# Cross-interaction tower in fp32: fourteen split tiles, h_b's products first, x copied over h_a, groups interleaved over partitions

## The chip, the cores and the metric

One program on one NeuronCore of a Trainium2 chip. The metric is the device time of one execution in microseconds (us). TensorE (PE in the profile) multiplies, VectorE (DVE), ScalarE (ACT) and GpSimd (POOL) do elementwise work, and SyncE (SP) issues most of the DMAs.

## The reference, cut to what matters

```python
e = jnp.stack([tbl_f[ids[:, f]] for f in range(32)], axis=1)       # 1024 x 32 x 64, in fp32

def cin(inputs, Ws, bs):                                            # two layers, 128 outputs each
    x0 = h = inputs
    for i in range(2):
        z = jnp.einsum('bhd,bmd->bhmd', h, x0).reshape(batch, H * M, dim)
        out = jax.nn.relu(jnp.einsum('bcd,oc->bod', z, Ws[i]) + bs[i][None, :, None])
        if i == 0: h = out[:, :64, :]; finals.append(out[:, 64:, :])
        else: finals.append(out)
    return jnp.sum(jnp.concatenate(finals, axis=1), axis=-1)        # 1024 x 192

h = jnp.concatenate([cin(e, ...), dense_ctx], axis=1)               # 208 features
y = relu(relu(h @ W_top1 + b_top1) @ W_top2 + b_top2) @ W_top3
```

Layer 0 needs all products of two of the 32 fields, layer 1 all products of 64 hidden rows with the 32 fields.

## The kernel before

The batch is worked through in 64 chunks of 16 samples; 16 samples times 64 elements are the 1024 columns (COLS) of every tile. A product tile has 128 partitions: 4 groups of 32 fields, each group multiplied by the fields rotated by another shift. `gather` (POOL) fetches the embedding rows into `gath`; `store` (SP) writes them to DRAM twice, one copy behind the other, so that a rotation is a plain read at an offset; `load_x4`, `load_front` and `load_back` (SP) bring x, the shifts 0 to 3 (`front`, double buffered) and the shifts 4 to 7 (`back`).

Two tiles make a unit. Chunk c has two units of layer 0 (l0 0 and l0 1, x times front) and eight of layer 1: a0 to a3 and b0 to b3, which are h_a and h_b (the hidden rows in PSUM in two arrangements) times front (numbers 0 and 1) and back (2 and 3). DVE makes each unit with one multiplication of 2048 elements a partition (`product`, L478), and TensorE sums units into `acc0` (layer 0) or `acc1` (layer 1).

A tile goes to TensorE in one of two ways (`use`). A whole tile is fp32 as it is. A split tile is rounded by ACT into a high part (`high_part`, L692), the remainder is formed by a subtraction (`low_part`, on POOL at L319 for b0, b1, b2 and l0 1, on DVE at L510 for a2, l0 0 and one tile of a3), and three faster multiplications are done: high with the weights' high and low parts, low with the high part. `POOL_LOWS` and `DVE_LOWS` say which units are split and by whom; 13 tiles of 20 are. The buffer rings are `cut` (3), `high` and `low` (3) and `whole` (4).

Every engine runs the same loop over c, in an order written out by hand, and semaphores tie them together. In step c:

- DVE (L551): b0, a0, b1, a1, the layer-1 sums of chunk c-1 (`sums1`, L520), b2, b3, a2, a3, then l0 0 of chunk c+2, the a2 subtraction, l0 1 of chunk c+2, the squares' subtraction (`low_squares`, L515), the a3 subtraction, the l0 0 subtraction.
- POOL (L331): subtractions of b0; row numbers (`rows`, L293); subtractions of b1 and b2; the gather of chunk c+3; a wait for DVE's l0 0 subtraction (L340); the l0 1 subtraction.
- ACT: high b0, `relu_out1` of chunk c-1 (L741, acc1 into `relu1`), high b1, `square`, high b2, four of the sixteen layer-0 sums (`sums0`, L730), high a2, `spread_b` (acc0 to h_b, L711), high a3, high l0 0, `spread_a` (acc0 to h_a, L721), high l0 1, the other twelve sums.
- TensorE: layer 1 of chunk c (`layer1`, units in the order of `L1`), then layer 0 of chunk c+2 (`layer0`), which waits until the sums of chunk c+1 have freed acc0.

In the first 61 steps all of this is there; in the last two there is no layer 0. Then follow the three dense layers.

Of the kernel before, what the change touches and what calls it, by code (L numbers as in the profile page):

```python
# [6 lines left out]
FIELDS, DIM, BATCH, OUTS = 32, 64, 1024, 128  # L7
HID = OUTS // 2
GROUPS = 128 // FIELDS
CHUNK = 16  # L10
# [21 lines left out]
SUMS_EARLY = 4  # L32
# [3 lines left out]
FIRST += [(h, u) for h in range(HALVES0) for u in L1[:4]]  # L36
FIRST_FRONT = len(FIRST)
FIRST += [(h, u) for h in range(HALVES0) for u in L1[4:]]
# [4 lines left out]
PARTS = 3  # L43
BANK = 512
# [6 lines left out]
def dlrm_tower(nc, ids, table_base, tables, dense, w0_im, w0_mi, w0_sq, b0, w1_whole, w1_cut, b1,  # L51
# [5 lines left out]
    with ctx:  # L57
# [22 lines left out]
        high_one = sb("high_one", [128, 1, COLS], f32r)  # L80
        low_one = sb("low_one", [128, 1, COLS], f32r)
        relu1 = sb("relu1", [OUTS, COLS])
        squares = relu1[0:FIELDS, :]
        squares_parts = sb("squares_parts", [3 * FIELDS, COLS], f32r)
        w0_sq_sb = sb("w0_sq_sb", [FIELDS, OUTS])
# [16 lines left out]
        assert FULL0 + STAGED <= PAIR * COLS // OUTS  # L102
# [21 lines left out]
        first_squares_made = sem("first_squares_made")  # L124
# [24 lines left out]
        squares_low_made = sem("squares_low_made")  # L149
        unit_used = sem("unit_used")  # L150
        acc0_free = sem("acc0_free")
        acc1_free = sem("acc1_free")
        summed1 = sem("summed1")
        h_a_ready = sem("h_a_ready")
        h_b_ready = sem("h_b_ready")
        top_ready = sem("top_ready")
# [28 lines left out]
        for k in range(1, CHUNKS):  # L185
            order += [(k, u) for u in L1]
            order += [(k + 2, u) for u in L0] if k + 2 < CHUNKS else []
        pairs = [x for x in order if x[1] != "squares"]
# [3 lines left out]
        split_units = [x for x in pairs if x[1] in SPLIT]  # L192
        dve_lows = [x for x in pairs if x[1] in DVE_LOWS]
# [9 lines left out]
        def place(units, n, c, unit):  # L203
            k = number(c) if isinstance(c[0], int) else 8 + c[1]
            at = units.index((k, unit))
            return at % n, (k - units[at - n][0], units[at - n][1]) if at >= n else None

# [22 lines left out]
        def parts(c, unit):  # L230
# [3 lines left out]
            _, last = place(single_units, 1, c, unit)  # L234
            return high_one, low_one, last
# [43 lines left out]
        def first_shifts(g, lo, hi, h):  # L279
            src = twice((0, 0))[GROUPS * lo + g + 1:GROUPS * lo + g + 1 + FIELDS, half(h)]  # L280
            return bass.AP(src.tensor, src.offset, [[COLS, FIELDS], [GROUPS * COLS, hi - lo], [1, HALF]])

# [3 lines left out]
        def _(pool):  # L286
# [9 lines left out]
            def gather(c):  # L296
                p = c[1]
                if not is_first(c):
# [3 lines left out]
                    else:  # L302
                        pool.wait_ge(stored[p], (c[0] + p - 1) * (16 * GROUPS))
                pool.wait_ge(rows_ready, number(c) + 1)
# [565 lines left out]
```

## Time and profile before

| | us |
|---|---|
| median of 3 runs | 2034.13 |
| lowest, highest | 2033.67, 2034.53 |
| the profiled execution | 2033.31 |
| its span (first to last instruction) | 2031.5 |
| DVE busy | 1950.3 (96%) |
| ACT busy | 1704.3 (84%) |
| POOL busy | 1671.5 (82%) |

The granted TensorE clock is 0.998 of full speed over the span. The busy share of the DMA engines is 0.79 in the steady part, at 167 GB/s. A busy time tells how long instructions were on an engine; an instruction that is held by something else after it has started counts as busy too, so durations of equal instructions have to be compared. Instructions of one engine overlap a little, so the pitch from one start to the next start, and not the duration, is what adds up.

### The profile page before, as it was taken

Reading aid. Unit: us, or ns where it says so; the run is one execution under the profiler, and the core shown is the slowest. Engines: PE = TensorE matmul, PEld = TensorE weight load, DVE = VectorE, ACT = ScalarE, POOL = GpSimd, SP = SyncE. Lnnn points to the kernel's source line nnn. Section 1 sums busy time; section 2 is a strip of 40 time slices with the busy share of each in tenths; the row PEclk is TensorE's granted clock in tenths of the full one; section 3 lists DMA queues with packets and bytes.
Section 4 is the critical chain, followed back from the end, with each engine's and each line's share of the span. In section 5 each row is a group of like instructions: output and inputs, shape, how many; then the busy total and the mean of one; then the engine's idle time right before and its main releaser. Section 6 shows DMA issues by size and latency. Waiting matters only on the chain.

```text
span 2031.5 us, 28187 instructions
## 1 busy us (share of the span) xinstructions
PE 2009.6 (99%) x6984; PEld 1311.1 (65%) x6984; DVE 1950.3 (96%) x977; ACT 1704.3 (84%) x3095; POOL 1671.5 (82%) x828
## 2 busy tenths in 40 slices
PE   7899999999999999999999999999999999999999
PEld 3566666666666666666666666666666666666664
DVE  4899999999999999999999999999999999999991
ACT  4789888888888888888888888888888888888872
POOL 2688988988988988988988988988988988988850
PEclk9999999999999999999999999999999999999999
DMA  8977877877877877777777777777777778778740
GB/s 191 193 162 161 177 167 159 177 168 159 174 167 162 174 165 164 173 164 166 172 166 165 171 165 166 171 166 166 169 167 167 170 166 168 168 165 170 168 93 0
DMA packets 122274, 330.19 MB, mean 163 GB/s; under 512 B 25873, under 2 KB 42417, under 8 KB 122258
## 3 DMA queue, kind: packets, MB, share of 16 engines
q1 hardware_dynamic: 111986, 318.43, 73.2%
q0 software_dynamic: 8192, 8.40, 2.2%
q10 hardware_dynamic: 2080, 3.17, 0.6%
q8 instruction: 7, 0.11, 0.0%
q14 instruction: 9, 0.07, 0.0%
HBM read 313.12 MB, written 16.78 MB: 162 GB/s over the span
## 4 chain that ended last, share of the span: by engine, by line
PE 94%; DMA 2%; ACT 1%; issue 1%; POOL 1%; SPq 1%; DVE 1%; DVEq 0%; ACTq 0%; POOLq 0%
PE acc L597 93%; DMA x_twice<-gath 1%; PE h_a L672 1%; PE acc L672 1%; PE h_b L672 1%; POOL low L319 0%; ACT acc L730 0%; POOL gath L307 0%; DVE whole L478 0%; ACT h_b L711 0%; DMA gath<-in_tables,rows_sb 0%; ACT high L692 0%; SPq L400 0%; ACT h_a L721 0%; SPq L366 0%
## 5 line engine op out<-in xcount | busy, mean ns | idle before, releaser
L319 POOL TENSOR_TENSOR low<-cut,high 128x1024 fp32r<-128x1024 f32 x504 | 1194.0, 2402 | 240.3 <-PE acc L597 98.0
L692 ACT ACTIVATE high<-cut 128x2048 fp32r<-128x2048 f32 x378 | 725.4, 1919 | 148.9 <-DVE cut L478 140.3
L597 PE MATMUL acc<-whole,w_sb 128*128 128x512 f32 x1764 | 797.5, 592 | 0.0
L597 PE MATMUL acc<-high,w_high 128*128 128x512 f32 x1512 | 552.9, 447 | 5.0 <-ACT h_a L721 2.5
L597 PEld LDWEIGHTS acc<-whole,w_sb 128*128 128x128 f32 x1764 | 333.3, 189 | 321.7 <-issue 302.0
L307 POOL DMA_INDIRECT gath<-in_tables,rows_sb x256 | 469.2, 1833 | 69.9 <-issue 62.1
L597 PE MATMUL acc<-high,w_low 128*128 128x512 f32 x1512 | 468.2, 391 | 0.0
L597 PE MATMUL acc<-low,w_high 128*128 128x512 f32 x1512 | 405.8, 390 | 3.5 <-POOL low L319 2.8
L597 PEld LDWEIGHTS acc<-high,w_high 128*128 128x128 f32 x1512 | 279.9, 188 | 164.4 <-issue 115.4
L597 PEld LDWEIGHTS acc<-low,w_high 128*128 128x128 f32 x1512 | 284.1, 188 | 64.9 <-POOL low L319 4.0
L597 PEld LDWEIGHTS acc<-high,w_low 128*128 128x128 f32 x1512 | 284.2, 188 | 63.2
L478 DVE TENSOR_TENSOR cut<-x,front 128x2048 f32<-128x2048 f32 x126 | 319.5, 2537 | 5.2 <-DMA front<-x_twice 4.6
L510 DVE TENSOR_TENSOR low<-cut,high 128x2048 fp32r<-128x2048 f32 x126 | 289.3, 2296 | 0.1
L478 DVE TENSOR_TENSOR cut<-h_b,front 128x2048 f32<-128x2048 f32 x126 | 287.6, 2282 | 0.0
L478 DVE TENSOR_TENSOR whole<-h_a,front 128x2048 f32<-128x2048 f32 x126 | 287.3, 2280 | 0.0
L730 ACT ACTIVATE acc<-acc,b_sb 64x64 f32<-64x64 f32 x1024 | 281.5, 275 | 1.6
L711 ACT ACTIVATE h_b<-acc,b_sb 32x1024 f32<-32x1024 f32 x252 | 270.3, 1073 | 3.9
L730 ACT ACTIVATION_READ_ACCUMULATOR acc<-acc,b_sb (+1 forms) x1024 | 210.5, 206 | 0.0
L700 ACT ACTIVATE relu<-x 32x1024 f32<-32x1024 f32 x63 | 66.8, 1061 | 103.8 <-DVE feats L520 93.7
L478 DVE TENSOR_TENSOR cut<-h_b,back 128x2048 f32<-128x2048 f32 x63 | 143.6, 2280 | 0.0
L478 DVE TENSOR_TENSOR cut<-h_a,back 128x2048 f32<-128x2048 f32 x63 | 143.6, 2280 | 0.0
L478 DVE TENSOR_TENSOR whole<-h_b,back 128x2048 f32<-128x2048 f32 x63 | 143.6, 2280 | 0.0
(62 smaller groups left out, 1179.0 us busy)
## 6 DMA issues: line engine op xcount, KB each, us to landing
front<-x_twice SPq DMA_DIRECT2D x504, 256.0 KB, 6.0
back<-x_twice SPq DMA_DIRECT2D x252, 512.0 KB, 8.6
x<-x_twice SPq DMA_DIRECT2D x252, 128.0 KB, 2.6
x_twice<-gath SPq DMA_DIRECT2D x256, 64.0 KB, 1.6
gath<-in_tables,rows_sb POOLq DMA_INDIRECT x256, 7.2
back<-x_twice SPq DMA_DIRECT2D x8, 256.0 KB, 12.7
front<-x_twice SPq DMA_DIRECT2D x8, 128.0 KB, 5.9
front<-x_twice ACTq DMA_DIRECT2D x8, 128.0 KB, 7.7
```

The source lines that it names most:

```text
L307: pool.indirect_dma_start(gath[p][:, j * DIM:(j + 1) * DIM], None, tables, bass.IndirectOffsetOnAxis(ap=rows_sb[p][:, j:j + 1], axis=0),). ...
L319: op = pool.tensor_tensor(l[:, e, :], made(c, unit)[:, e, :], h[:, e, :].bitcast(f32), ALU.subtract)
L478: dve.tensor_tensor(made(c, unit)[:, :, :], a, b, ALU.mult).then_inc(unit_made, 1)
L510: dve.tensor_tensor(l[:, 0:n, :], made(c, unit)[:, 0:n, :], h[:, 0:n, :].bitcast(f32), ALU.subtract).then_inc(dve_low_made, 1)
L597: last = pe.matmul(acc[:, cols], w, x[:, cols], start=start, stop=stop)
L672: last = pe.matmul(acc_top[n % TOPS][0:m, :], w, x, start=i == 0, stop=i == len(operands) - 1)
L692: act.activation(h[:, 0:n, :], made(c, unit)[:, 0:n, :], ACT.Copy).then_inc(high_made, 1)
L700: act.activation(squares, x4[0:FIELDS, :], ACT.Square)
L711: last = act.activation(h_b[g * FIELDS:(g + 1) * FIELDS, :], acc0[lo:lo + FIELDS, :], ACT.Relu, bias=b0_sb[lo:lo + FIELDS, 0:1])
L730: last = act.activation(cols, cols, ACT.Relu, bias=b0_sb[0:FEATS0, 0:1], accum_out=feats0[0:FEATS0, bass.ds(number(c) * CHUNK + b, 1)])
```

## The change

- a1's first tile becomes a split tile (14 instead of 13), its subtraction done by DVE; there are now two buffers for single split tiles.
- DVE makes b0, b1, (sums1), b2, b3, a0, a1, a2, a3; then the a2 and a1 subtractions, l0 0, l0 1, the a3 subtraction, the l0 0 subtraction. TensorE takes the units as b0, b3, b1, a0, b2, a1, a2, a3.
- ACT copies x over h_a (`lift`) once a3 is made, and l0 0 and l0 1 read that copy in PSUM. `spread_a` now comes behind l0 1, last in ACT's step, and layer 0 of TensorE waits for it.
- `relu_out1` stands first in ACT's step and works in place in acc1; sums1 reads acc1, and TensorE's next layer 1 waits for sums1 (summed1). The layer-0 sums run in two halves of eight, behind `spread_b` and behind high a3.
- The squares are taken from `gath` (128 x 256), their subtraction moves from DVE to POOL, between `rows` and b1's subtraction, and twelve DMAs of SP bring the three parts into `squares_parts` each chunk.
- The groups are interleaved over the partitions (partition 4 f + g holds field f of group g) and group g takes shifts 4 g + u + 1 instead of 4 u + g + 1, so that a partition's successive shifts are neighbouring rows in DRAM.

```diff
@@ tables
-L1 = [("b", 0), ("a", 0), ("b", 1), ("a", 1), ("b", 2), ("b", 3), ("a", 2), ("a", 3)]
+L1 = [("b", 0), ("b", 1), ("b", 2), ("b", 3), ("a", 0), ("a", 1), ("a", 2), ("a", 3)]
+L1_USES = [("b", 0), ("b", 3), ("b", 1), ("a", 0), ("b", 2), ("a", 1), ("a", 2), ("a", 3)]
-DVE_LOWS = {("a", 2): 2, ("a", 3): 1, ("l0", 0): 2}
+DVE_LOWS = {("a", 1): 1, ("a", 2): 2, ("a", 3): 1, ("l0", 0): 2}
@@ gpsimd
+            def low_squares(c):
+                pool.wait_ge(squares_made, number(c))
+                pool.tensor_tensor(squares_low[:, :], squares_full[:, :], squares_high[:, :].bitcast(f32),
+                                   ALU.subtract).then_inc(squares_low_made, 1)
...
                 if exists(after(ahead(c))):
                     rows(after(ahead(c)))
+                if exists(ahead(c)):
+                    low_squares(ahead(c))
                 low_part(c, ("b", 1))
                 low_part(c, ("b", 2))
@@ sync
-                    s = GROUPS * lo + g + 1
-                    src = x[s:s + FIELDS, :]
-                    rows = bass.AP(src.tensor, src.offset, [[COLS, FIELDS], [GROUPS * COLS, hi - lo], [1, COLS]])
-                    sp.dma_start(to[g * FIELDS:(g + 1) * FIELDS, :, :], rows).then_inc(done, 16)
+                    src = x[SPAN * g + lo + 1:SPAN * g + lo + 1 + FIELDS, :]
+                    rows = bass.AP(src.tensor, src.offset, [[COLS, FIELDS], [COLS, hi - lo], [1, COLS]])
+                    sp.dma_start(to[g::GROUPS, :, :], rows).then_inc(done, 16)
...
+            def move_squares(c):
+                sp.wait_ge(squares_low_made, number(c))
+                if not is_one(c):
+                    sp.wait_ge(unit_used, count(order, c, "squares", 1))
+                w = PER_GROUP * DIM
+                for n, part in enumerate((squares_high, squares_high, squares_low)):
+                    for g in range(GROUPS):
+                        sp.dma_start(squares_parts[n * FIELDS:(n + 1) * FIELDS, g * w:(g + 1) * w].bitcast(f32),
+                                     part[g * FIELDS:(g + 1) * FIELDS, :].bitcast(f32)).then_inc(squares_in, 16)
...
                     load_front(ahead(c), 0)
                     sp.wait_ge(unit_made, count(pairs, c, ("a", 1)))
                     load_front(ahead(c), 1)
+                    move_squares(ahead(c))
@@ vector
-                x = x4 if kind == "l0" else h_a if kind == "a" else h_b
+                x = h_b if kind == "b" else h_a if kind == "a" or is_lifted(c) else x4
...
             def sums1(c):
-                dve.wait_ge(acc1_free, number(c) + 1)
+                dve.wait_ge(relu1_made, number(c) + 1)
@@ tensor
             def layer0(c):
                 pe.wait_ge(acc0_free, number(c))
+                if not is_one(c):
+                    pe.wait_ge(h_a_ready, number(c) - 1)
                 use(c, ("l0", 0), acc0, start=True)
-                pe.wait_ge(squares_low_made, number(c))
+                pe.wait_ge(squares_in, number(c) * (16 * SQUARE_MOVES))
...
             def layer1(c):
-                pe.wait_ge(acc1_free, number(c))
-                for unit in L1:
+                pe.wait_ge(summed1, number(c))
+                for unit in L1_USES:
@@ scalar
+            def lift(c):
+                act.wait_ge(x4_in, number(c) * (16 * GROUPS))
+                act.wait_ge(unit_made, count(pairs, c, ("a", 3), back=2))
+                act.activation(h_a[:, :], x4[:, :], ACT.Copy).then_inc(lifted, 1)
...
             def step(c):
+                relu_out1(before(c))
                 high_part(c, ("b", 0))
-                relu_out1(before(c))
+                if exists(ahead(c)):
+                    square(ahead(c))
                 high_part(c, ("b", 1))
-                if exists(ahead(c)):
-                    act.wait_ge(summed1, number(c))
-                    square(ahead(c))
                 high_part(c, ("b", 2))
                 if exists(after(c)):
-                    sums0(after(c), 0, SUMS_EARLY)
+                    spread_b(after(c))
+                    sums0(after(c), 0, CHUNK // 2)
                 high_part(c, ("a", 2))
+                if exists(ahead(c)):
+                    lift(ahead(c))
+                high_part(c, ("a", 1))
+                high_part(c, ("a", 3))
                 if exists(after(c)):
-                    spread_b(after(c))
-                high_part(c, ("a", 3))
+                    sums0(after(c), CHUNK // 2, CHUNK)
                 if exists(ahead(c)):
                     high_part(ahead(c), ("l0", 0))
+                    high_part(ahead(c), ("l0", 1))
                 if exists(after(c)):
                     spread_a(after(c))
```

On DVE, the end of a step in the kernel before: a2's product, a3's, then the layer-0 part (x times front) and the subtractions; the names read out<-in.

```order
L478 TENSOR_TENSOR cut<-h_a,back 128x2048
L478 TENSOR_TENSOR whole<-h_a,back 128x2048
L478 TENSOR_TENSOR cut<-x,front 128x2048
L510 TENSOR_TENSOR low<-cut,high 128x2048
L478 TENSOR_TENSOR cut<-x,front 128x2048
L515 TENSOR_TENSOR squares_parts<-relu,squares_parts 32x1024
L510 TENSOR_TENSOR low_one<-whole,high_one 128x1024
L510 TENSOR_TENSOR low<-cut,high 128x2048
```

The same place in the changed kernel.

```order
L530 TENSOR_TENSOR cut<-h_a,back 128x2048
L530 TENSOR_TENSOR whole<-h_a,back 128x2048
L562 TENSOR_TENSOR low<-cut,high 128x2048
L562 TENSOR_TENSOR low_one<-whole,high_one 128x1024
L530 TENSOR_TENSOR cut<-h_a,front 128x2048 x2
L562 TENSOR_TENSOR low_one<-whole,high_one 128x1024
L562 TENSOR_TENSOR low<-cut,high 128x2048
```

Behind a3's product now comes a2's subtraction instead of l0 0's product; the layer-0 products read h_a, a1's subtraction is new and the squares' is gone.

On POOL, the first step of the loop before, from the l0 1 subtraction of chunk 2 and b0's (four tiles) to the gather.

```order
L319 TENSOR_TENSOR low<-cut,high 128x1024 x4
L293 TENSOR_TENSOR rows_sb<-ids_sb,base_sb 128x4
L319 TENSOR_TENSOR low<-cut,high 128x1024 x4
L307 DMA gath<-in_tables,rows_sb 128x64 x4
L319 TENSOR_TENSOR low<-cut,high 128x1024 x2
```

The same in the changed kernel.

```order
L346 TENSOR_TENSOR low<-cut,high 128x1024 x4
L316 TENSOR_TENSOR rows_sb<-ids_sb,base_sb 128x4
L354 TENSOR_TENSOR squares_low<-squares_full,squares_high 128x256
L346 TENSOR_TENSOR low<-cut,high 128x1024 x4
L334 DMA gath<-in_tables,rows_sb 128x64 x4
L346 TENSOR_TENSOR low<-cut,high 128x1024 x2
```

The squares' subtraction now stands between the row numbers and the four tiles of b1 and b2.

## Rows read from the trace of the kernel before

**Rows 1.** The page, busy times of the engines over the span.
```profile
PE 2009.6 (99%) x6984; PEld 1311.1 (65%) x6984; DVE 1950.3 (96%) x977; ACT 1704.3 (84%) x3095; POOL 1671.5 (82%) x828
```
**Rows 2.** Timeline of DVE, one step: start, duration, engine, line, out<-in.
```profile
1000.58 1.21 DVE L520 TENSOR_REDUCE feats<-relu 128x1024 f32 x1
...
1010.50 2.80 DVE L478 TENSOR_TENSOR cut<-x,front 128x2048 f32<-128x2048 f32 x1
1013.22 2.28 DVE L510 TENSOR_TENSOR low<-cut,high 128x2048 fp32r<-128x2048 f32 x1
1015.42 2.28 DVE L478 TENSOR_TENSOR cut<-x,front 128x2048 f32<-128x2048 f32 x1
1017.73 1.22 DVE L515 TENSOR_TENSOR squares_parts<-relu,squares_parts 32x1024 fp32r<-32x1024 f32 x1
1018.98 1.23 DVE L510 TENSOR_TENSOR low_one<-whole,high_one 128x1024 fp32r<-128x1024 f32 x1
1020.12 2.28 DVE L510 TENSOR_TENSOR low<-cut,high 128x2048 fp32r<-128x2048 f32 x1
1022.33 2.28 DVE L478 TENSOR_TENSOR cut<-h_b,front 128x2048 f32<-128x2048 f32 x1
...
1031.12 1.21 DVE L520 TENSOR_REDUCE feats<-relu 128x1024 f32 x1
```
**Rows 3.** Timeline of POOL in the same step (in brackets: idle before, and who ended it).
```profile
1001.56 0.20 POOL L293 TENSOR_TENSOR rows_sb<-ids_sb,base_sb 128x4 int32<-128x4 int32 x1
1001.71 9.44 POOL L319 TENSOR_TENSOR low<-cut,high 128x1024 fp32r<-128x1024 f32 x4
1011.30 2.83 POOL L307 DMA_INDIRECT gath<-in_tables,rows_sb  x1
...
1022.66 9.51 POOL L319 TENSOR_TENSOR low<-cut,high 128x1024 fp32r<-128x1024 f32 x4 [2.88 <-DVE low L510]
```
**Rows 4.** Timelines, early step: POOL's four tiles, and DVE's first x product beside them.
```profile
85.48 9.42 POOL L319 TENSOR_TENSOR low<-cut,high 128x1024 fp32r<-128x1024 f32 x4
...
93.69 3.37 DVE L478 TENSOR_TENSOR cut<-x,front 128x2048 f32<-128x2048 f32 x1
```
**Rows 5.** Timeline, step before last: POOL's six tiles, and DVE's a2 subtraction beside them.
```profile
1943.73 14.18 POOL L319 TENSOR_TENSOR low<-cut,high 128x1024 fp32r<-128x1024 f32 x6 [0.28 <-ACT high L692]
...
1957.26 2.80 DVE L510 TENSOR_TENSOR low<-cut,high 128x2048 fp32r<-128x2048 f32 x1
```
**Rows 6.** Timeline of PE: a whole pair, split groups, a3's tiles, l0 0.
```profile
1016.06 3.59 PE L597 MATMUL acc<-whole,w_sb 128*128 128x512 f32 x8
...
1019.96 0.62 PE L597 MATMUL acc<-high,w_low 128*128 128x512 f32 x2
...
1022.23 0.62 PE L597 MATMUL acc<-high_one,w_high 128*128 128x512 f32 x2
...
1023.14 1.88 PE L597 MATMUL acc<-whole,w_sb 128*128 128x512 f32 x4
...
1026.06 0.62 PE L597 MATMUL acc<-high,w_low 128*128 128x512 f32 x2
```
**Rows 7.** Timeline of ACT: spread_b, the last layer-0 sum, high b0.
```profile
1010.36 4.33 ACT L711 ACTIVATE h_b<-acc,b_sb 32x1024 f32<-32x1024 f32 x4
...
1024.94 0.30 ACT L730 ACTIVATE acc<-acc,b_sb 64x64 f32<-64x64 f32 x1
...
1025.23 1.95 ACT L692 ACTIVATE high<-cut 128x2048 fp32r<-128x2048 f32 x1
```
**Rows 8.** Timeline, last step: ACT's relu of layer 1, and PE behind it.
```profile
1972.43 1.11 ACT L741 ACTIVATE relu<-acc,b_sb 128x1024 f32<-128x1024 f32 x1 [2.18 <-PE acc L597]
...
1973.59 0.73 PE L597 MATMUL acc<-high,w_high 128*128 128x512 f32 x2 [1.20 <-ACT relu L741]
```
**Rows 9.** The page's DMA issues: KB each, median us to landing.
```profile
front<-x_twice SPq DMA_DIRECT2D x504, 256.0 KB, 6.0
```
**Rows 10.** The page's costliest groups: busy, mean ns | idle before, and who ended it.
```profile
L478 DVE TENSOR_TENSOR cut<-x,front 128x2048 f32<-128x2048 f32 x126 | 319.5, 2537 | 5.2 <-DMA front<-x_twice 4.6
```

More of the change, by code:

```diff
@@ L9 @@
 GROUPS = 128 // FIELDS
+SPAN = FIELDS // 2 // GROUPS
 CHUNK = 16
@@ L43 @@
 PARTS = 3
+SINGLES = 2
+SQUARE_MOVES = 3 * GROUPS
 BANK = 512
@@ L185, in dlrm_tower @@
         for k in range(1, CHUNKS):
-            order += [(k, u) for u in L1]
+            order += [(k, u) for u in L1_USES]
             order += [(k + 2, u) for u in L0] if k + 2 < CHUNKS else []
-        pairs = [x for x in order if x[1] != "squares"]
+        pairs = [(n, u) for n in (1, 2) for u in L0 if u != "squares"]
+        for k in range(1, CHUNKS):
+            pairs += [(k, u) for u in L1]
+            pairs += [(k + 2, u) for u in L0 if u != "squares"] if k + 2 < CHUNKS else []
         whole_units = [x for x in pairs if SPLIT.get(x[1]) != PAIR]
@@ L191, in dlrm_tower @@
         single_units = [x for x in pairs if SPLIT.get(x[1]) == 1]
-        split_units = [x for x in pairs if x[1] in SPLIT]
-        dve_lows = [x for x in pairs if x[1] in DVE_LOWS]
+        high_order = [u for u in L1 if u in SPLIT and u not in (("a", 1), ("a", 2), ("a", 3))]
+        high_order += [("a", 2), ("a", 1), ("a", 3)]
+        split_units = [x for x in pairs if x[0] in (1, 2) and x[1][0] == "l0"]
+        for k in range(1, CHUNKS):
+            split_units += [(k, u) for u in high_order]
+            split_units += [x for x in pairs if x[0] == k + 2 and x[1][0] == "l0"]
+        dve_lows = [(n, ("l0", 0)) for n in (1, 2)]
+        for k in range(1, CHUNKS):
+            dve_lows += [(k, ("a", 2)), (k, ("a", 1)), (k, ("a", 3))]
+            dve_lows += [(k + 2, ("l0", 0))] if k + 2 < CHUNKS else []
         pool_lows = [x for x in pairs if x[1] in POOL_LOWS]
@@ L233, in parts @@
                 return high[r], low[r], last
-            _, last = place(single_units, 1, c, unit)
-            return high_one, low_one, last
+            r, last = place(single_units, SINGLES, c, unit)
+            return high_one[r], low_one[r], last
         def cut_weights(unit):
@@ L386, in _ @@
                 for g in range(GROUPS):
-                    rows = slice(g * FIELDS, (g + 1) * FIELDS)
-                    sp.dma_start(front[0][rows, 0:PAIR, half(h)], first_shifts(g, 0, PAIR, h))\
+                    sp.dma_start(front[0][g::GROUPS, 0:PAIR, half(h)], first_shifts(g, 0, PAIR, h))\
                         .then_inc(first_front0_in[h], 16)
+                if h == 0:
+                    sp.wait_ge(first_squared, 1)
+                    w = PER_GROUP * DIM
+                    for g in range(GROUPS):
+                        sp.dma_start(squares[:, g * w:(g + 1) * w], squares_full[g * FIELDS:(g + 1) * FIELDS, :])\
+                            .then_inc(first_squares_in, 16)
             store((0, 1))
@@ L590, in first_squares @@
             def first_squares(h):
-                pe.wait_ge(first_squares_made, h + 1)
-                pe.matmul(acc0[:, half(h)], w0_sq_sb[:, :], squares[:, half(h)], start=False, stop=False)
+                pe.wait_ge(first_squares_in, 16 * GROUPS)
+                pe.matmul(acc0[:, half(h)], w0_sq_sb, squares[:, half(h)], start=False, stop=False)
             def banks(acc, w, x, start=False, stop=False):
@@ L694, in square @@
             def square(c):
[L695 to L701 removed]
+                p = c[1]
+                act.wait_ge(gathered[p], (c[0] + 1) * (16 * PER_GROUP))
+                if not is_one(c):
+                    act.wait_ge(squares_in, (number(c) - 1) * (16 * SQUARE_MOVES))
+                act.activation(squares_full[:, :], gath[p][:, :], ACT.Square)
+                act.activation(squares_high[:, :], gath[p][:, :], ACT.Square).then_inc(squares_made, 1)
             def spread_b(c):
@@ L717, in spread_a @@
                     act.wait_ge(first_made, first(1, ("a", 3)))
+                elif exists(after(c)):
+                    act.wait_ge(unit_made, count(pairs, after(c), ("l0", 1)))
                 else:
@@ L831 @@
     i = np.arange(FIELDS)
+    p = np.arange(128)
     order = np.r_[HID:OUTS, 0:HID]
```

141 lines of the change are left out of this document (65 added, 76 removed).

## The prediction, made before the changed kernel ran

> **What bounds the kernel now.** I read the busy times first, then one step on each engine. PE is busy 99% of the span and DVE 96% [rows 1], which alone would say that TensorE is the bound. The timelines say otherwise. One step takes 30.54 us (sums1 to sums1, 1000.58 to 1031.12 [rows 2]).
>
> TensorE's own work in a step, by pitches: a group of two fp32r multiplications takes 0.454 (five from 1019.96 to 1022.23), a pair of whole tiles 3.45 (1016.06 to 1019.96, less one group), one whole tile half of that, 1.72 [rows 6]. Before: six split pairs at 6 groups (16.35), three whole pairs (10.35), a3 (1.72 and three groups, 3.09), the squares (about one group, 0.47): 30.26. The step has 0.28 more, and it is where PE goes from a3 to l0 0: from 1023.14 to 1026.06 stand 1.72 and two groups, 2.63, and 0.29 of waiting, just as ACT ends the last layer-0 sum (1024.94 plus 0.30) that frees acc0 [rows 6, 7]. So PE has a little slack.
>
> DVE has no idle, but one instruction is too long. The first x product takes 2.80 where the second, of the same form, takes 2.28 [rows 2]. POOL's four tiles run from 1001.71 to 1011.15 [rows 3]. The x product started at 1010.50, and ended at 1013.30, 2.15 after POOL's end. In an early step it starts 1.21 before POOL's end (94.90) and takes 3.37, so it ends 2.16 after it [rows 4]. In a step without layer 0 the a2 subtraction stands at this place: it starts 0.65 before POOL's end (1957.91), takes 2.80 and ends 2.15 after it [rows 5]. So a DVE instruction with two SBUF operands doesn't run beside POOL's subtraction: it is held until POOL's instruction is done, whatever it computes. The products that read h_a or h_b, in PSUM, are not held (eight between 1022.33 and 1041.04 at a pitch of 2.20, from four products in 1022.33 to 1031.12 [rows 2], with POOL busy beside them [rows 3]).
>
> POOL in turn waits for DVE: its next four tiles start at 1022.66, 0.26 after the end (1022.40) of the l0 0 subtraction [rows 2, 3]. That closes a loop. From DVE's l0 0 subtraction: 0.26, four tiles 9.45 (pitch 2.36 each), row numbers 0.15, four tiles 9.44, together 19.30 on POOL; then DVE from POOL's end to the end of the next l0 0 subtraction, 1011.15 to 1022.40, 11.25. The sum is 30.55, the step. **The bound is this loop between POOL and DVE**, with DVE alone at about 30.0 (0.52 of holding off) and PE at 30.26 close below. This is the Trainium skill's rule too (SBUF — State Buffer, SBUF: two separate sides): VectorE, with two SBUF inputs, and a GpSimd instruction exclude each other for a whole instruction; what it would let happen otherwise is the third rival.
>
> **The change, part by part.** Zero is the end of the l0 0 subtraction, and E the end of POOL's last tile of b2.
>
> POOL's part of the loop: the same eight tiles and row numbers, 19.30, and the squares' subtraction, 128 x 256. No row has it. From below it is a quarter of a tile, 0.59; from above a tile's slope put on the row numbers' pitch (0.15 plus 252/1020 of 2.21) is 0.70, and with the duration of the row numbers on top 0.9 [rows 3]. I take 0.70, since a fixed part shows in the row numbers. E is at 20.0.
>
> DVE reaches the a2 subtraction after eight products and sums1: 8 x 2.198 + 1.13, less 0.07 of overlap, 18.65. That is the place where rows 5 show the very instruction being held. POOL's last tile began at 17.6, so DVE is held for 1.35, more than the 0.65 of before. After E: the a2 subtraction 2.07 to the next start, a1's 1.14, l0 0 2.20, l0 1 2.20 (both read PSUM now, and are not held), a3's 1.14, l0 0's 2.28: 11.03. The squares' 1.25 and the longer 2.31 are gone, a1's 1.14 has come [rows 2]. So the loop is 20.0 + 11.03 = **31.03**, 0.49 more than 30.54. What DVE saves lies mostly before the hold, where it is waiting anyway: without it DVE would need 18.72 + 11.09 = 29.8.
>
> TensorE: one whole tile becomes split in another unit: two whole pairs (6.90) and two singles (6.18) for three pairs and one single, 29.9 instead of 30.26. Saved in full, this would be 0.36 a step, but PE waits for POOL: b0's low parts are ready at 0.26 + 9.45 and reach it at about 9.9. PE would like them at 7.1 + 1.8 = 8.9, and stands there about 1.0 a step.
>
> ACT: gains a tile of rounding (1.0), the copy of x (1.1), loses most of the squares; it was busy 1704 [rows 1] or 26.6 a step and comes to 27.6, below 31. Its order matters once: high b2 from 7.8 (b2 is made at 7.7), 1.9, spread_b 4.35, eight sums at 0.29, high a2 1.9 [rows 7] end at 18.6, 1.4 before E. So nothing, but if that margin were gone each 0.1 would cost 6 us in all.
>
> spread_a as ACT's last item ends at about 31.8, and PE wants layer 0 at 32.1. Nothing, with 0.3 of cover; PE's 1.0 of waiting lies behind it.
>
> The relu first: 0.2 after PE's last multiplication of layer 1 (at about 1.1), 1.1 for the relu, 1.95 for high b0 [rows 7, 8]: b0's high part is there at about 4.3, and POOL comes to b0 at 5.0. Covered by 0.6. sums1 before PE's layer 1: sums1 ends at 5.6, PE starts layer 1 at 7.1. Nothing.
>
> SP and the DMAs: twelve more issues stand ahead of the back loads, which leave at 19 now. Even at 0.5 an issue (my guess) these leave before 25, and they are due only at b2 of the next step, 36.5. The second front load is issued behind a1 (14.4) and is due at l0 1 (25.3), against 6.0 to landing [rows 9]. Nothing, with some 4 of margin. The interleaving changes which partitions a DMA writes; no row shows such a DMA, so its price is between nothing and what the fourth rival has: if landing took 11 instead of 6 the margin would be gone.
>
> Start and end: DVE's two squares' subtractions in the start go (2.5) and the start waits 4.6 for front loads [rows 10], which may shrink or grow: -4, between -7 and +1. In the last step, b0's rounding now waits for the relu, and POOL's two tiles for that: relu, 1.95, 0.26, 4.72 and a handover against the 1.8 that PE has to do meanwhile cost some 3 us of PE once: +3.
>
> Sum: 61 steps x 0.49 = +29.9, start -4, end +3: +29. Against the profiled execution, 2033.3, that is 2062; the median before is 0.8 above the profiled execution, which I leave within the range. With 0.59 or 0.9 for the squares it is 2055 or 2074.
>
> **The rivals.**
>
> *The hold doesn't decide* (a2's subtraction slips in beside or ahead of b2's last tile). Then DVE needs 29.8, PE 29.9, and the next loop counts: PE's last multiplication, 0.2, relu 1.05, high b0 1.95, 0.2, two tiles 4.72, 0.1: 8.2, where PE has layer 0 (5.9) and b0's high groups (1.8), 7.75, to do. PE waits 0.4 a step: 30.3, 61 x -0.25 = -15, about 2017. It decides as soon as POOL is done before DVE's a2 subtraction, that is if POOL's chain were 1.35 shorter. Against it: rows 4 and 5 end at the same 2.15 after POOL, whatever the overlap.
>
> *PE alone is the bound*, as 99% busy would say. 61 x (29.9 - 30.54) = -39, 1995. It needs the relu loop to hide as well.
>
> *DVE gets in between two tiles.* The page named above says that the holder has it for one instruction. In the sum this changes nothing, because DVE arrives 1.0 behind the start of the last tile; had POOL been later by 1.1 (b0's rounding late behind the relu), DVE would go first, and the step fall to the relu loop's 30.3, 2017. I count it with the first rival.
>
> *ACT is late at a2.* ACT's chain from b2's product to high a2 ends 1.4 before E. If it took 2 us more and ended at 20.5, DVE would go on 0.5 later still, the step would be 31.5 and the time 2033 + 61 x 1.0 - 1 = 2093. A front load that lands late costs the same. For it: ACT's step is fuller by 1.0. Against it: the margins of 1.4 and 4, and durations on ACT that hardly vary.
>
> *It comes out even.* If the squares' subtraction were as short as the row numbers (a pitch of 0.15), the step would be 30.5, and the time 2030 to 2035. The row numbers have 4 elements a partition and the squares 256, which speaks against it.
>
> **How the numbers follow.** Forecast 0.62, 2062 (2052 to 2075). The relu loop, with the order on POOL and DVE turned, 0.15 at 2017. PE alone 0.05 at 1995. ACT or a DMA late 0.12 at 2075 to 2095. Even 0.06. The range from 2030 to 2092 leaves out the faster cases, 0.20. Measurements of this kernel can tell 0.2% (4 us) from no change: faster 0.20, within 0.2% 0.06, slower 0.74.
>
> **What would show it.** In the profile after: a step of 31.0 from sums1 to sums1; the a2 subtraction at 3.5 instead of 2.28, ending 2.15 after POOL's fourth tile, and both l0 products at 2.28; POOL's squares' subtraction at 0.6 to 0.8; PE waiting about 1 us a step for POOL's b0; no idle of DVE at the l0 products. It is wrong if a2's subtraction has 2.28, if the squares' subtraction is near 0.2, or if DVE waits for ACT or a DMA.

## The result, and the profile after

| us | before | after |
|---|---|---|
| median (4 runs each) | 2034.20 | 2059.14 |
| lowest to highest | 2033.67 to 2034.53 | 2058.12 to 2059.79 |
| span of the profiled execution | 2031.5 | 2058.0 |

The ratio is 1.0122, with a 95% interval of 1.0105 to 1.0140: 25 us slower. 2062 was forecast, within 2030 to 2092.

The busy times from the page of the changed kernel, to compare with [rows 1]:

```profile
PE 1995.6 (97%) x7110; PEld 1336.3 (65%) x7110; DVE 1977.7 (96%) x976; ACT 1732.2 (84%) x3219; POOL 1598.3 (78%) x891
```

PE and POOL are busy less. DVE is busy more, although it has less to do. One step of DVE (timeline: start, duration, engine, line, out<-in), to compare with [rows 2]:

```profile
997.93 2.28 DVE L562 TENSOR_TENSOR low<-cut,high 128x2048 fp32r<-128x2048 f32 x1
1000.13 4.47 DVE L530 TENSOR_TENSOR cut<-h_b,front 128x2048 f32<-128x2048 f32 x2
1004.53 1.20 DVE L567 TENSOR_REDUCE feats<-acc 128x1024 f32 x1
...
1016.65 2.27 DVE L530 TENSOR_TENSOR whole<-h_a,back 128x2048 f32<-128x2048 f32 x1
1018.85 3.48 DVE L562 TENSOR_TENSOR low<-cut,high 128x2048 fp32r<-128x2048 f32 x1
1022.25 1.21 DVE L562 TENSOR_TENSOR low_one<-whole,high_one 128x1024 fp32r<-128x1024 f32 x1
1023.38 4.47 DVE L530 TENSOR_TENSOR cut<-h_a,front 128x2048 f32<-128x2048 f32 x2
1027.78 1.21 DVE L562 TENSOR_TENSOR low_one<-whole,high_one 128x1024 fp32r<-128x1024 f32 x1
1028.91 2.28 DVE L562 TENSOR_TENSOR low<-cut,high 128x2048 fp32r<-128x2048 f32 x1
1031.11 4.47 DVE L530 TENSOR_TENSOR cut<-h_b,front 128x2048 f32<-128x2048 f32 x2
```

The step is 30.98 (1000.13 to 1031.11). There is no idle, and one instruction is too long: a2's subtraction takes 3.48, where the l0 0 subtraction of the same form takes 2.28. POOL in the same step, to compare with [rows 3]:

```profile
1000.45 9.53 POOL L346 TENSOR_TENSOR low<-cut,high 128x1024 fp32r<-128x1024 f32 x4 [4.54 <-DVE low L562]
1009.91 0.23 POOL L316 TENSOR_TENSOR rows_sb<-ids_sb,base_sb 128x4 int32<-128x4 int32 x1
1010.05 0.77 POOL L354 TENSOR_TENSOR squares_low<-squares_full,squares_high 128x256 fp32r<-128x256 f32 x1
1010.75 9.42 POOL L346 TENSOR_TENSOR low<-cut,high 128x1024 fp32r<-128x1024 f32 x4
1020.31 2.84 POOL L334 DMA_INDIRECT gath<-in_tables,rows_sb  x1
```

POOL's fourth tile ends at 1020.17, and DVE's a2 subtraction at 1022.33, 2.16 later, as in [rows 4, 5]. POOL itself begins 0.24 after the l0 0 subtraction (1000.21). So the loop is 0.24, 9.46, 0.14, 0.70 (the squares) and 9.42, together 19.96 up to the end of POOL's tiles, and from 1020.17 to the end of the next l0 0 subtraction at 1031.19 DVE's 11.02: 30.98. The Trainium skill's rule (SBUF — State Buffer, SBUF: two separate sides) is that of a VectorE instruction with two SBUF inputs and a GpSimd instruction that reads SBUF, the later one waits for the whole of the other. These rows agree: a2's subtraction starts 1.32 before POOL's end and ends 2.16 after it.

PE has become one that waits. Its b0 in the same step (timeline):

```profile
1008.73 0.61 PE L638 MATMUL acc<-high,w_low 128*128 128x512 f32 x2
1010.03 1.20 PE L638 MATMUL acc<-low,w_high 128*128 128x512 f32 x4 [0.69 <-POOL low L346]
```

The low groups could have begun at 1009.18, one group after 1008.73; they begin 0.85 later, when POOL's b0 is done.

Where the 26.5 us of span come from: DVE's first b0 of the steady order stands at 70.6 instead of 75.0 (-4.4); the 61 steps take 0.42 more each (1889.4 instead of 1863.6 from that b0 to the one of step 62, +25.8); and from there to the end it is 98.0 instead of 92.9 (+5.1).

### The profile page after: what moved, and what is told of

It is laid out like the page before. It is cut to its first block, busy times and chain, and to the rows that moved or that the text cites. A ratio compares the mean times of both kernels' runs of the same rounds, so it can differ in the third digit from the quotient of the medians.

```text
span 2058.0 us, 29453 instructions
## 1 busy us (share of the span) xinstructions
PE 1995.6 (97%) x7110; PEld 1336.3 (65%) x7110; DVE 1977.7 (96%) x976; ACT 1732.2 (84%) x3219; POOL 1598.3 (78%) x891
## 3 DMA queue, kind: packets, MB, share of 16 engines
q1 hardware_dynamic: 108146, 343.38, 52.1%
## 4 chain that ended last, share of the span: by engine, by line
PE 83%; POOL 8%; DVE 5%; issue 2%; SPq 1%; DMA 1%; ACT 0%; POOLq 0%; DVEq 0%; ACTq 0%
PE acc L638 81%; POOL low L346 8%; DVE cut L530 2%; DVE whole L530 1%; DVE low L562 1%; DVE whole L554 1%; PE h_a L714 1%; PE acc L714 1%; PE h_b L714 1%; PE acc L627 0%; DMA back<-x_twice 0%; SPq L422 0%; SPq L401 0%; DMA front<-x_twice 0%; SPq L432 0%
## 5 line engine op out<-in xcount | busy, mean ns | idle before, releaser
L638 PE MATMUL acc<-whole,w_sb 128*128 128x512 f32 x1512 | 691.0, 593 | 0.2 <-DVE whole L530 0.2
L638 PE MATMUL acc<-high,w_high 128*128 128x512 f32 x1512 | 524.0, 428 | 3.1 <-ACT high L734 3.1
L638 PE MATMUL acc<-low,w_high 128*128 128x512 f32 x1512 | 414.9, 397 | 45.0 <-POOL low L346 45.0
L638 PEld LDWEIGHTS acc<-whole,w_sb 128*128 128x128 f32 x1512 | 286.7, 190 | 263.0 <-issue 242.1
L334 POOL DMA_INDIRECT gath<-in_tables,rows_sb x256 | 356.1, 1391 | 69.5 <-issue 61.1
L562 DVE TENSOR_TENSOR low<-cut,high 128x2048 fp32r<-128x2048 f32 x126 | 359.2, 2851 | 0.0
L530 DVE TENSOR_TENSOR cut<-h_b,front 128x2048 f32<-128x2048 f32 x126 | 281.9, 2275 | 0.0
L530 DVE TENSOR_TENSOR whole<-h_a,front 128x2048 f32<-128x2048 f32 x126 | 281.7, 2273 | 0.0
L530 DVE TENSOR_TENSOR cut<-h_a,front 128x2048 f32<-128x2048 f32 x122 | 273.0, 2276 | 0.0
L562 DVE TENSOR_TENSOR low_one<-whole,high_one 128x1024 fp32r<-128x1024 f32 x126 | 152.3, 1210 | 0.0
```

The lines of the kernel that those rows point to most:

```text
L334: pool.indirect_dma_start(gath[p][:, j * DIM:(j + 1) * DIM], None, tables, bass.IndirectOffsetOnAxis(ap=rows_sb[p][:, j:j + 1], axis=0),). ...
L530: dve.tensor_tensor(made(c, unit)[:, :, :], a, b, ALU.mult).then_inc(unit_made, 1)
L562: dve.tensor_tensor(l[:, 0:n, :], made(c, unit)[:, 0:n, :], h[:, 0:n, :].bitcast(f32), ALU.subtract).then_inc(dve_low_made, 1)
L638: last = pe.matmul(acc[:, cols], w, x[:, cols], start=start, stop=stop)
```

## The experiments

The theory: each step is as long as the loop of POOL's tiles, the a2 subtraction that they hold, and the subtractions of DVE for which POOL waits. The rivals: TensorE (with what it waits for), ACT or the DMAs. All kernels below start from the changed one unless it is said otherwise. Steps are means of DVE's layer-1 sums over some 60 steps, or one step where a timeline is shown.

### Longer and shorter POOL chains

**The squares' subtraction twice.**

```diff
+                pool.tensor_tensor(squares_low[:, :], squares_full[:, :], squares_high[:, :].bitcast(f32),
+                                   ALU.subtract).then_inc(extra_made, 1)
+                pool.wait_ge(extra_made, number(c))
                 pool.tensor_tensor(squares_low[:, :], squares_full[:, :], squares_high[:, :].bitcast(f32),
```

> The changed kernel, with POOL's subtraction of the squares done twice, one behind the other (the same result). Theory: POOL's chain is 0.75 to 0.85 longer, the held a2 subtraction too, and each of the 61 steps: 2105 to 2111 us. Rival (POOL was busy only 78% of the span and has 4.5 us of idle in each step, which takes it up): 2059.

Measured 2106.97 us, ratio to before 1.036 (1.034 to 1.038). The step is 31.78, 0.81 longer. POOL's timeline has the operation twice:

```profile
1001.94 0.77 POOL L355 TENSOR_TENSOR squares_low<-squares_full,squares_high 128x256 fp32r<-128x256 f32 x1
1002.79 0.73 POOL L358 TENSOR_TENSOR squares_low<-squares_full,squares_high 128x256 fp32r<-128x256 f32 x1
```

DVE's timeline, at the end of POOL's tiles, has a2's subtraction held 0.79 longer (3.48 in the changed kernel):

```profile
1010.75 4.27 DVE L566 TENSOR_TENSOR low<-cut,high 128x2048 fp32r<-128x2048 f32 x1
```

An engine with over 4 us of idle in each step cost the kernel all that it was given.

**The same operation put into the kernel before** (of two weight tiles, its result unused, between the row numbers and b1).

```diff
                     rows(after(ahead(c)))
...
+                pool.tensor_tensor(extra[:, :, :], w_low[:, 0:2, :].bitcast(f32), w_high[:, 0:2, :].bitcast(f32),
+                                   ALU.subtract).then_inc(extra_made, 1)
```

> The kernel before with one thing added: a subtraction of 128 x 256 on POOL between the row numbers and b1 (of two weight tiles, its result unused). Theory: POOL's part of the loop grows by 0.70, the first x product is held 1.2 instead of 0.5, the step is 31.25 and the time 2034 + 61 x 0.70 = 2077 us. Rival (TensorE bounds the kernel before; POOL has 2.9 us of idle a step to take 0.7 up): 2034.

Measured 2073.99 us, ratio 1.0196 (1.0180 to 1.0211), 40 us: 0.65 for each of the 61 steps. The x product, 2.80 in [rows 2], takes 3.45 here (DVE's timeline):

```profile
999.89 3.45 DVE L486 TENSOR_TENSOR cut<-x,front 128x2048 f32<-128x2048 f32 x1
```

So the kernel before was bound by this loop too, and this one part of the change by itself costs more than the whole change did.

**DVE's squares' subtraction cut to 2 columns in the kernel before** (the low parts of the other columns are stale).

```diff
-                dve.tensor_tensor(squares_parts[2 * FIELDS:, :], squares, squares_parts[0:FIELDS, :].bitcast(f32),
+                k = is_first(c) or (isinstance(c[0], int) and number(c) < 4)
+                n = COLS if k else 2
+                dve.tensor_tensor(squares_parts[2 * FIELDS:, 0:n], squares[:, 0:n],
...
```

> The kernel before, with DVE's subtraction of the squares cut from 1024 to 2 columns from the fourth chunk on (the low parts of the other columns are stale). Theory (the loop over POOL and the held x product bounds the kernel before too, TensorE's 30.26 close behind): 1.1 leaves the loop, and TensorE takes over, 30.3 a step: 2014 to 2022 us. Rival (TensorE bounds the kernel before, as its 99% say): 2034. Rival (DVE alone bounds it, no other engine near): 1.1 x 61 less, 1967.

Measured 2019.31 us, ratio 0.9928 (0.9910 to 0.9946). The step is 30.27 and not 29.5: 1.1 was taken from DVE, the step fell by 0.28, and then TensorE's 30.26 was the limit. DVE's x product in two steps that follow each other:

```profile
1001.55 3.64 DVE L478 TENSOR_TENSOR cut<-x,front 128x2048 f32<-128x2048 f32 x1
...
1031.87 3.62 DVE L478 TENSOR_TENSOR cut<-x,front 128x2048 f32<-128x2048 f32 x1
```

It is held longer than before (2.80), and the step is shorter all the same: DVE now arrives early and waits out what it has saved, while TensorE has no idle in the steady steps. The 30.26 that the prediction gave for TensorE's own work holds.

**The squares' subtraction moved behind b2's tiles** (run sq_behind_b2; SP's moves of the squares go behind the back loads too).

```diff
-                if exists(ahead(c)):
-                    low_squares(ahead(c))
                 low_part(c, ("b", 1))
                 low_part(c, ("b", 2))
+                if exists(ahead(c)):
+                    low_squares(ahead(c))
```

> The changed kernel, with POOL's subtraction of the squares behind b2's tiles instead of ahead of b1's, and SP's twelve moves of the squares behind the back loads. Theory (the loop from POOL's tiles over the held a2 subtraction back to POOL bounds the step): the 0.70 us of the squares leaves the loop, the step falls from 30.98 to about 30.3, where the loop over the relu, high b0 and POOL's b0 stands too, and the time to 2016 to 2020 us; a2's subtraction is held 0.5 instead of 1.2. Rival (TensorE, ACT or the DMAs bound it): the same work is done, so 2059, or a little more if the squares come late.

Measured 2054.87 us, ratio 1.0101 (1.0084 to 1.0117), only 4 us less than the changed kernel, so the expectation failed. DVE's timeline from a2's subtraction on:

```profile
1018.52 2.77 DVE L563 TENSOR_TENSOR low<-cut,high 128x2048 fp32r<-128x2048 f32 x1
1021.21 1.76 DVE L563 TENSOR_TENSOR low_one<-whole,high_one 128x1024 fp32r<-128x1024 f32 x1
```

And POOL's:

```profile
1009.74 9.39 POOL L346 TENSOR_TENSOR low<-cut,high 128x1024 fp32r<-128x1024 f32 x4
1019.09 2.80 POOL L354 TENSOR_TENSOR squares_low<-squares_full,squares_high 128x256 fp32r<-128x256 f32 x1
```

b2's tiles now end at 1019.13, and a2's subtraction is held 0.5 instead of 1.2, as expected. But the squares' subtraction, asked for at 1019.09, waited behind it and went in ahead of DVE's next one, though DVE's two stand back to back: a1's took 1.76 instead of 1.21. What left the first hold came back in the second.

This is one of two orders that the trace has. a1's subtraction takes 1.76 in 39 steps. In 21 others POOL does its squares right behind its tile, though DVE has been waiting just as long (0.6), and a2's subtraction is held for both. One of these, on DVE and on POOL:

```profile
1111.16 3.49 DVE L563 TENSOR_TENSOR low<-cut,high 128x2048 fp32r<-128x2048 f32 x1
...
1111.74 0.76 POOL L354 TENSOR_TENSOR squares_low<-squares_full,squares_high 128x256 fp32r<-128x256 f32 x1
```

So the engines don't take turns strictly; which of two waiting instructions goes first stays open. In either order DVE pays for the squares (steps of 30.83 and 31.0).

**The same subtraction between the first and second gather**, where DVE makes its two products out of PSUM (SP's moves stay behind the back loads).

```diff
                     ).then_inc(gathered[p], 16)
+                    if j == 0 and squares_of:
+                        low_squares(squares_of)
...
```

> As the run sq_behind_b2, but POOL's subtraction of the squares stands between the first and the second gather, where DVE makes the two l0 products out of PSUM. Theory (a DVE instruction with two SBUF operands and a POOL instruction take turns, also between two neighbouring DVE instructions): the squares now hold nobody, the step falls to 30.3, a2's subtraction is held 0.5 and a1's takes 1.21 again: 2014 to 2020 us. Rival (the step of 30.82 in that run had another bound, ACT's chain from b3 to high a2 or a late DMA): 2045 to 2055.

Measured 2024.55 us, ratio 0.9951 (0.9936 to 0.9966): 35 us less than the changed kernel and 10 less than the one before. The step in DVE's timeline is 30.36:

```profile
1003.56 2.78 DVE L565 TENSOR_TENSOR low<-cut,high 128x2048 fp32r<-128x2048 f32 x1
1006.27 1.21 DVE L565 TENSOR_TENSOR low_one<-whole,high_one 128x1024 fp32r<-128x1024 f32 x1
...
1033.92 2.79 DVE L565 TENSOR_TENSOR low<-cut,high 128x2048 fp32r<-128x2048 f32 x1
```

a1's subtraction has 1.21 again. POOL's tiles in the same step:

```profile
1015.47 9.59 POOL L348 TENSOR_TENSOR low<-cut,high 128x1024 fp32r<-128x1024 f32 x4 [3.77 <-DVE low L565]
...
1025.15 9.41 POOL L348 TENSOR_TENSOR low<-cut,high 128x1024 fp32r<-128x1024 f32 x4
```

The loop still adds up to the step, without the squares: 0.25, 9.54, 0.14 and 9.41 on POOL, 19.34, and DVE's 11.02, together 30.36. The theory's reason held and its time did not: the total is 4 to 10 us above the range. The mean step is 30.38 where 30.3 was put, 5 us over 61 steps. The first three steps are 3 us slower than in the changed kernel (34.5 for the first), but they begin 2.3 earlier.

### The other candidates

**a1 left whole**, 13 split tiles.

```diff
-DVE_LOWS = {("a", 1): 1, ("a", 2): 2, ("a", 3): 1, ("l0", 0): 2}
+DVE_LOWS = {("a", 2): 2, ("a", 3): 1, ("l0", 0): 2}
...
```

> The changed kernel, with a1 left whole (13 split tiles, as before the change). Theory: a1's subtraction, 1.14, leaves DVE's part of the loop behind the hold, the loop falls to 29.8, and TensorE's own 30.3 or the loop over the relu takes over: 2016 to 2022 us. Rival (TensorE bounds the changed kernel): its work grows by 0.36 a step, 2080.

Measured 2042.74 us, ratio 1.0044 (1.0027 to 1.0060): neither 2016 to 2022 nor 2080. The step is 30.7. The direction is the theory's, the size wasn't. ACT's timeline shows what took over:

```profile
1023.82 1.09 ACT L786 ACTIVATE acc<-acc,b_sb 128x1024 f32<-128x1024 f32 x1 [2.02 <-PE acc L636]
1024.84 1.91 ACT L732 ACTIVATE high<-cut 128x2048 fp32r<-128x2048 f32 x1
```

And POOL's, at b0:

```profile
1026.82 4.79 POOL L345 TENSOR_TENSOR low<-cut,high 128x1024 fp32r<-128x1024 f32 x2 [0.83 <-ACT high L732]
```

This is the first rival's loop, which is real: the relu waits for TensorE, high b0 for the relu, POOL's b0 for high b0, and TensorE for POOL's b0. a2's subtraction is still held (3.49), but DVE now waits 0.73 for ACT ahead of it. In the kernel with 13 tiles TensorE's own time is 30.3, not 29.9, and the prediction's 0.4 for this loop on top is 30.7, which fits the step; the 0.4 itself is worked out and not read from the trace. I had put 30.3 for both and left the 0.4 out.

**The relu behind high b0 again.**

```diff
-                relu_out1(before(c))
                 high_part(c, ("b", 0))
+                relu_out1(before(c))
```

> The changed kernel, with ACT's relu of layer 1 behind high b0 again. Theory: b0's rounding is not what POOL waits for at b0 (it comes from the l0 1 tiles), so 2056 to 2060 us, less only in the last step. Rival (the loop over the relu bounds the changed kernel): that loop loses 1.0, and the time some 20 to 40 us.

Measured 2056.62 us, ratio 1.0112 (1.0092 to 1.0132). The step stays (30.97). By DVE's timeline it now waits for the relu and is held less for it:

```profile
1006.70 1.23 DVE L567 TENSOR_REDUCE feats<-acc 128x1024 f32 x1 [1.02 <-ACT acc L788]
...
1021.02 2.34 DVE L562 TENSOR_TENSOR low<-cut,high 128x2048 fp32r<-128x2048 f32 x1
```

1.02 of idle has come, 1.14 of holding has gone: 3.48 became 2.34. Both are the slack ahead of the end of POOL's tiles.

**TensorE takes b0's low groups behind b3.**

```diff
+                use_high(c, ("b", 0), acc1)
+                use(c, ("b", 3), acc1)
+                use_low(c, ("b", 0), acc1)
...
```

> The changed kernel, with TensorE taking b0's high groups, then b3, then b0's low groups, so that it no longer stands at b0's low part. Theory (POOL and DVE bound the step, and TensorE's 0.7 to 0.9 of waiting is only their shadow): the wait goes, the step stays at 30.98, 2057 to 2061 us. Rival (TensorE is the bound, waits included): 0.8 x 61 less, 2010.

Measured 2059.26 us, ratio 1.0124 (1.0106 to 1.0143). The wait at b0 is gone, but not the waiting: TensorE now stands at b3, which DVE makes late (PE's timeline):

```profile
1011.87 3.70 PE L638 MATMUL acc<-whole,w_sb 128*128 128x512 f32 x8 [0.71 <-DVE whole L530]
```

It waits some 0.7 a step in both kernels, and the step stays at 30.98. So TensorE follows DVE and POOL; the rival of TensorE as the bound would have given 2010.

**No copy of x over h_a.**

```diff
-                if exists(ahead(c)):
-                    lift(ahead(c))
...
-                x = h_b if kind == "b" else h_a if kind == "a" or is_lifted(c) else x4
+                x = h_b if kind == "b" else h_a if kind == "a" else x4
```

> The changed kernel without the copy of x over h_a; the l0 products read x4 in SBUF as before. Theory: they stand where POOL only gathers, nothing holds them, and the loop gains 0.1 at most by their pitch: 2058 to 2066 us; the gathers beside them take 1.9 again. Rival (the copy saves conflicts of the l0 products with POOL): 0.5 a step and more, 2090.

Measured 2093.11 us, ratio 1.0290 (1.0271 to 1.0309), 34 us more than with the copy; the theory's figure was wrong, for a reason that neither side had. POOL's timeline:

```profile
1006.10 2.83 POOL L334 DMA_INDIRECT gath<-in_tables,rows_sb  x1 [0.16 <-issue]
1009.24 3.02 POOL L334 DMA_INDIRECT gath<-in_tables,rows_sb  x1 [0.30 <-issue]
1012.56 1.90 POOL L334 DMA_INDIRECT gath<-in_tables,rows_sb  x1 [0.30 <-issue]
1014.76 3.03 POOL L334 DMA_INDIRECT gath<-in_tables,rows_sb  x1 [0.30 <-issue]
1017.80 9.49 POOL L346 TENSOR_TENSOR low<-cut,high 128x1024 fp32r<-128x1024 f32 x4
```

The l0 products themselves aren't held (4.48 for the two). But from a2's subtraction on, all of DVE's instructions have two SBUF operands, and the gathers, 0.94 each where DVE reads PSUM, take up to 3.0. They end at 1017.79, after the l0 0 subtraction (1016.98), so POOL starts late and waits for nobody any more: its own chain is the step, 31.54. The Trainium skill describes such a wait (SBUF — State Buffer, SBUF: two separate sides, the box on DMAs that GpSimd issues) for VectorE's two-port modes: GpSimd can't write the descriptors meanwhile. Here the longer gathers go with fp32 instructions with two SBUF inputs. Whether it is the same wait is not shown: a gather also reads its row numbers from SBUF.

**The steady loads in blocks of 32 partitions**, every fourth shift, as before the change. (The weights are left interleaved: the sums are of other products.)

```diff
-                    src = x[SPAN * g + lo + 1:SPAN * g + lo + 1 + FIELDS, :]
-                    rows = bass.AP(src.tensor, src.offset, [[COLS, FIELDS], [COLS, hi - lo], [1, COLS]])
-                    sp.dma_start(to[g::GROUPS, :, :], rows).then_inc(done, 16)
+                    src = x[GROUPS * lo + g + 1:GROUPS * lo + g + 1 + FIELDS, :]
+                    rows = bass.AP(src.tensor, src.offset, [[COLS, FIELDS], [GROUPS * COLS, hi - lo], [1, COLS]])
+                    sp.dma_start(to[g * FIELDS:(g + 1) * FIELDS, :, :], rows).then_inc(done, 16)
...
```

> The changed kernel with the steady loads of x4, front and back laid out in blocks of 32 partitions with every fourth shift, as before (the weights are left interleaved, so the sums are of other products; the work is the same). Theory: the loads take 6.0 and 8.6 to land instead of 4.2 and 5.7, all within their margins: 2057 to 2063 us. Rival (the changed kernel lives off its faster loads): the l0 products wait for front, 2075 or more.

Measured 2098.75 us, ratio 1.0318 (1.0299 to 1.0337). The rival was nearer, but the wait is at another load. DVE's timeline, at b2:

```profile
1027.01 2.29 DVE L530 TENSOR_TENSOR cut<-h_b,back 128x2048 f32<-128x2048 f32 x1 [1.76 <-DMA back<-x_twice]
```

SP's, ahead of it:

```profile
1006.34 4.96 SPq L422 DMA_DIRECT2D squares_parts<-squares_high  x8
1011.34 2.50 SPq L422 DMA_DIRECT2D squares_parts<-squares_low  x4
1014.11 1.86 SPq L401 DMA_DIRECT2D back<-x_twice  x4
```

The twelve moves of the squares hold the back loads up for 7.5 us, and the four of them need 12.9 together (1014.11 to 1027.0). The 8.9 to landing on that kernel's page is the median of one. DVE waits for a back load in 62 steps, 1.5 on the mean. So the new layout is worth 40 us in this kernel, with the twelve moves ahead of the back loads; blocks with the moves behind them were not run. The layout is two things at once, the interleaved partitions and the neighbouring rows in DRAM, and this run undoes both.

### A version that beats both

**All together** (run best): squares between the gathers, row numbers behind the gather, b0 apart on TensorE, and POOL no longer waiting for DVE's l0 0 subtraction.

```diff
-                    pool.wait_ge(dve_low_made, count(dve_lows, ahead(c), ("l0", 0)))
...
```

> All of it together: the squares' subtraction between the first and second gather, the row numbers behind the gather and ahead of l0 1, no wait of POOL for DVE's l0 0 subtraction (the port makes it wait anyway), TensorE with b0 apart. Theory: POOL's part of the loop is 0.26 + 18.9 or a little less, DVE's 11.03, 30.0 to 30.2, and TensorE's own 29.95 just below it: 1998 to 2010 us. Rival (a port conflict comes back at l0 1, where POOL no longer waits): 2020 or more.

Measured 2024.08 us, ratio 0.9947 (0.9933 to 0.9960), no better than the squares' place alone. The step is 30.35, in turns of 30.0 and 30.65. In the longer ones a new wait stands ahead of a2's subtraction in DVE's timeline:

```profile
1033.44 2.67 DVE L565 TENSOR_TENSOR low<-cut,high 128x2048 fp32r<-128x2048 f32 x1 [0.44 <-ACT high L754]
```

And the conflict that the rival names is in POOL's timeline: its l0 1 tiles start beside DVE's l0 0 subtraction and take 5.91 instead of 4.75.

```profile
1012.98 5.91 POOL L348 TENSOR_TENSOR low<-cut,high 128x1024 fp32r<-128x1024 f32 x2 [2.00 <-ACT high L754]
```

Both the time and the mechanism are the rival's; how much of the time that conflict makes up was not tested.

**Six sums ahead of high a2 instead of eight.**

```diff
-                    sums0(after(c), 0, CHUNK // 2)
+                    sums0(after(c), 0, 6)
...
```

> As the run best, but six of the sixteen layer-0 sums ahead of high a2 and ten behind high a3, instead of eight and eight. Theory (in that run a2's subtraction waited 0.44 for high a2, which came 0.6 late behind the sums): the wait goes, the step falls from 30.35 by 0.1 to 0.3, 2006 to 2018 us. Rival (ACT's chain as a whole, or the port, sets it): the wait comes back at the l0 products, and the time stays within 4 us of 2024.

Measured 2022.84 us, ratio 0.9944 (0.9930 to 0.9957). The wait for ACT has gone and the step has not changed (30.35, in turns of 30.0 and 30.65). The time is the rival's, but the wait did not come back at the l0 products. DVE's timeline:

```profile
1032.10 3.16 DVE L565 TENSOR_TENSOR low<-cut,high 128x2048 fp32r<-128x2048 f32 x1
```

In the longer steps 0.44 of waiting and 2.67 have become 3.16: a2's subtraction is held until POOL is done either way. In these steps POOL waits 0.87 for high b0 (0.2 in the others), which waits for the relu and TensorE. With 29.9 for TensorE and 30.0 for POOL and DVE, three loops are that close, and which of them makes up the last 0.35 stays open.

## Why the prediction was right, and where it was not

- *The bound before.* Confirmed from both sides: 0.65 a step for 0.70 given to POOL, and 30.27 with 1.1 taken from DVE, where TensorE's 30.26 takes over.
- *POOL's part and the squares.* 20.0 forecast, 19.96 measured; the squares 0.70 forecast and 0.70 measured, from start to start.
- *DVE's part.* 11.03 forecast, 11.02 measured; the a2 subtraction 3.50 forecast, 3.48 measured.
- *The step.* 31.03 forecast, 30.98 measured, and 0.42 more than before instead of 0.49, since the step before was 30.55 over all 61 and not 30.54, and the mean after 30.97. That is 4 us of the sum.
- *TensorE.* 1.0 of waiting at b0 forecast, 0.85 measured. Taken away there it comes back at b3, and the step stays (b0 apart).
- *ACT.* 27.6 busy a step forecast, 27.1 measured (1732 over 64). High a2 ends 18.56 after the l0 0 subtraction, 18.6 forecast; the terms written down for it add up to 18.3, and the 0.28 of idle ahead of `spread_b` makes up the rest.
- *Start and end.* -4 forecast, -4.4 measured; +3 forecast, +5.1 measured. The end is mis-sized by 2, which offsets half of the 4 above: DVE's last two sums1 wait 5.53 and 12.06 for the relu, where they waited 0.86 and 11.18.
- *The moved relu.* Covered, as forecast.
- *SP and the DMAs, "nothing".* The sum was right and the reasoning wrong. A SP issue takes 0.62 instead of the guessed 0.5. And the margin was reckoned with the landing of one DMA, where the last of four counts. In blocks it is exceeded (1.5 of waiting a step). The step that failed is "its price is between nothing and what the fourth rival has": the sum took it at nothing from rows of the old layout. It came out at nothing because loads of the new layout land sooner (4.2 instead of 6.0, 5.7 instead of 8.6), which the prediction did not forecast. That part of the right time is luck.
- *The copy of x.* The prediction took the pitch of the l0 products from it (0.1) and left the gathers out of the loop. With the copy three gathers of four take 0.94, and without it up to 3.0. The copy is worth 34 us, which the prediction didn't see.
- *The rivals.* The loop over the relu exists, and the step with 13 tiles fits the 0.4 over TensorE's own time that was worked out. TensorE alone is not the bound: the step is 30.98 against its 29.9. The third rival says that DVE would go first between two POOL instructions. With the squares behind b2 it does so in 39 steps, and in 21 it doesn't, so that step of the rival holds only in part.

So one POOL instruction of 0.70 in the wrong place costs more than the rest of the change brings: moved between the gathers (with SP's moves behind the back loads) it is worth 35 us, and what is left of the change is 10 us faster than the kernel before. Of the other parts, the copy and the new layout each save in the changed kernel (34 and 40 us), and the split tile costs 16 there (13 tiles). Whether it pays once the squares are moved was not tested.

## What to carry to other kernels

Compare the durations of equal instructions before trusting "no idle": an instruction of DVE that POOL holds is shown as busy. An engine with idle in every step can still be in the loop that bounds it, if its work must be done before an instruction that it holds; small work belongs where the other engine reads PSUM, as the squares between the gathers show. And before calling a DMA covered, take the time from the first issue of its group to the last landing.

## What the runs showed of the hardware that I had not expected

- A waiting POOL instruction (0.70) can go in between two DVE instructions that stand back to back: a1's subtraction takes 1.76 instead of 1.21. With DVE waiting 0.6 and POOL's next instruction right behind, DVE went first in 39 steps and POOL in 21.
- A gather's 0.94 becomes 1.9 to 3.0 beside DVE instructions with two SBUF operands.
- The loads in the new layout: 5.7 to landing of a back load against 8.9 in blocks, and a share of the 16 DMA engines on SP's queue of 52.1% against 77.8%, both for 343 MB. The packets are fewer too (108146 against 148466), as a DMA now reads neighbouring rows. Which of the two does it, the partitions or the rows, is not shown. The x loads change their partitions alone, and land in 2.5 against 2.6. The lines of the page after, then those of the run with blocks:

```profile
q1 hardware_dynamic: 108146, 343.38, 52.1%
...
back<-x_twice SPq DMA_DIRECT2D x252, 512.0 KB, 5.7
x<-x_twice SPq DMA_DIRECT2D x252, 128.0 KB, 2.5
...
q1 hardware_dynamic: 148466, 343.38, 77.8%
...
back<-x_twice SPq DMA_DIRECT2D x252, 512.0 KB, 8.9
x<-x_twice SPq DMA_DIRECT2D x252, 128.0 KB, 2.6
```

- The issue of such a DMA on SP takes longer: eight front loads 5.06 after, 4.00 in the run with blocks.
